# Results stored before the experts return, and the experts' rows added in DRAM by accumulating transfers, in a fused attention and mixture-of-experts layer

**Trace summary.** One profiled execution on the slowest core, in us unless ns is written; L12 is line 12 of the kernel. 1 busy time (PEld: TensorE's weight loads), 2 busy tenths in 40 slices (PEclk: granted clock), 3 DMA queues, 4 the chain that ended last, 5 costly groups with the idle time before them and its releaser, 6 DMA issues.

```text
span 218.2 us, 4961 instructions
## 1 busy us (share of the span) xinstructions
PE 206.7 (95%) x1406; PEld 180.5 (83%) x1407; DVE 148.7 (68%) x355; ACT 128.4 (59%) x305; POOL 150.0 (69%) x279
## 2 busy tenths in 40 slices
PE   4999999999999999989998899999999999999894
PEld 4787888988878799879887699998998988788893
DVE  2996969879767569797862557766665666545364
ACT  2385977877566766764784645545553445666741
POOL 3465793940288888888891149998989989886240
PEclk9999999999999999999999999999999999999999
DMA  5999999994055115511912213222322331000797
GB/s 157 292 383 321 216 277 211 141 248 189 5 128 149 37 40 126 141 40 37 228 53 73 59 54 92 77 62 82 87 76 75 85 89 49 30 0 4 207 332 232
DMA packets 26949, 28.27 MB, mean 130 GB/s; under 512 B 2579, under 2 KB 23066, under 8 KB 26288
## 3 DMA queue, kind: packets, MB, share of 16 engines
q1 hardware_dynamic: 24400, 23.77, 43.2%
q0 software_dynamic: 2528, 4.24, 6.2%
HBM read 14.28 MB, written 10.50 MB: 114 GB/s over the span
## 4 chain that ended last, share of the span: by engine, by line
PE 59%; POOL 24%; issue 5%; DVE 5%; DMA 4%; ACT 2%; POOLq 0%; SPq 0%; DVEq 0%
POOL scratch L463 16%; PE acc L1445 10%; PE big L1168 7%; PE big L1170 7%; PE big L1169 7%; POOL wel L438 6%; PE mid L1434 5%; PE acc L1228 4%; PE acc L1349 4%; PE big L1349 2%; PE mid L1296 2%; PE mid L1330 2%; PE mid L1198 2%; PE acc L1189 2%; POOL rows L447 2%
## 5 line engine op out<-in xcount | busy, mean ns | idle before, releaser
L515 POOL DMA_INDIRECT y_rows<-y,ids x47 | 47.1, 1003 | 12.2 <-issue 7.5
L463 POOL DMA_INDIRECT scratch<-rows,slot x32 | 35.1, 1096 | 17.8 <-DVE slot L744 12.7
L1349 PE MATMUL acc<-vr_all,pt 128*128 128x128 f32 x246 | 35.4, 279 | 0.6 <-ACT pt L1060 0.4
L1349 PEld LDWEIGHTS acc<-vr_all,pt 128*128 128x128 f32 x246 | 31.5, 191 | 2.0 <-issue 1.6
L889 DVE COPY eht<-mid 128x512 f32<-128x512 f32 (+1 forms) x24 | 16.3, 681 | 24.0 <-PE mid L1434 21.4
L794 DVE TENSOR_REDUCE negmax<-big 128x1 f32<-128x128 f32 (+7 forms) x32 | 23.9, 754 | 11.0 <-PE big L1317 10.6
L1060 ACT COPY pt<-mid 128x512 f32<-128x512 f32 (+3 forms) x48 | 22.8, 476 | 14.5 <-PE mid L1330 14.0
L1048 ACT ACTIVATE prob<-big,negmax 128x128 f32<-128x128 f32 (+7 forms) x32 | 23.7, 742 | 11.9 <-DVE negmax L794 11.7
L1134 ACT COPY y<-acc 128x256 f32<-128x256 f32 (+1 forms) x24 | 8.8, 367 | 35.7 <-PE acc L1445 35.7
L1445 PEld LDWEIGHTS acc<-wed,eht 128*128 128x128 f32 x188 | 24.4, 191 | 2.8 <-issue 1.0
L1445 PE MATMUL acc<-wed,eht 128*128 x188 | 25.0, 275 | 0.4 <-DVE eht L889 0.4
(11 more groups left out here) (143 smaller groups left out, 465.2 us busy)
## 6 DMA issues: line engine op xcount, KB each, us to landing
we_raw<-w_gate_up SPq DMA_DIRECT2D x4, 1024.0 KB, 10.7
scratch<-blank SPq DMA_DIRECT2D x1, 3120.0 KB, 28.7
xe<-scratch SPq DMA_DIRECT2D x24, 130.0 KB
q_raw<-qk_all SPq DMA_DIRECT2D x8, 256.0 KB, 5.1
k_raw<-qk_all SPq DMA_DIRECT2D x8, 256.0 KB, 5.1
wed<-w_down SPq DMA_DIRECT2D x1, 2048.0 KB, 32.7
expert_out<-y_rows SPq DMA_DIRECT2D x8, 256.0 KB, 4.8
out<-res SPq DMA_DIRECT2D x7, 256.0 KB, 4.3
```

What stands on the lines that cost most here:

```text
L463: pool.indirect_dma_start(scratch, bass.IndirectOffsetOnAxis(ap=slot[:, t:t + 1], axis=0), rows[:, t, :], None).then_inc(row_sent[t % FLY] ...
L515: pool.indirect_dma_start(y_rows, bass.IndirectOffsetOnAxis(ap=ids[:, t:t + 1], axis=0), y[p % NY][:, t % 2, :], None, bounds_check=NT * P ...
L1349: last = pe.matmul(weighed(b, g, r), pt[n % 2][:, cols], v, start=kb == 0 and (r == 0 or own_bank), stop=True, skip_group_check=True)
```

**Starting point.**

| | before |
|---|---|
| time, median of 3 runs | 220.41 us (219.6 to 220.43) |
| the profiled execution, its own time | 220.09 us |
| its span in the profile | 218.2 us |
| TensorE (PE) busy | 206.7 us, 95% |
| VectorE (DVE) busy | 148.7 us, 68% |
| ScalarE (ACT) busy | 128.4 us, 59% |
| GpSimd (POOL) busy | 150.0 us, 69% |
| granted clock | 1.0 |

**Reference program.**

```python
xn = _layernorm(x, axis=-1)
x = x + _L0_attn_ref(xn, w_q, w_k, w_v1, w_v2) + _L0_ffn_ref(xn, w_router, gate_up_proj, down_proj, w_gate, w_up, w_down)

# attention
scores = jnp.einsum('bqk,bsk->bqs', queries, keys) * scale        # causal
attn = jax.nn.softmax(scores, axis=-1)
return jnp.einsum('bqs,bse->bqe', attn, values)

# feed-forward
_, top_idx = jax.lax.top_k(logits, TOP_K)                          # TOP_K = 1, E = 16
scores = jax.nn.sigmoid(logits) * mask
masked_inputs = scores.T[:, :, None] * x[None, :, :]
gate, up = jnp.split(jnp.einsum('eth,ehf->etf', masked_inputs, gate_up_proj), 2, axis=-1)
expert_out = jnp.einsum('etf,efh->eth', up * jax.nn.silu(gate), down_proj)
shared = jax.nn.silu(x @ w_gate.T) * (x @ w_up.T) @ w_down.T
out = shared + expert_out.sum(axis=0)
```

**Patch.** Five of the eight groups (`EARLY`, batches 0 and 1 and the first half of batch 2) are stored to `out` as soon as their attention is added. After the last scatter GpSimd issues five transfers from DRAM to DRAM that add `y_rows` onto these stored groups; only three groups are still loaded to SBUF, and VectorE adds them. The rows of the first five groups are numbered in another order within their group, so that a block of `y_rows` lies as its block of `out`. The naming of the experts moves from the head of batch 1's second half to its end. `LATER` goes from 7 to 8: one more key block of batch 2 runs in phase C, the left-over `weigh` moves from step NP to step NP - 1 of phase D, and the order of transposes, scores and exponentials around it is altered, as is the order of a score and a `weigh` in batch 0.

```diff
@@ -206,17 +206,18 @@
         s_done, max_ready, exp_done = sem("s_done"), sem("max_ready"), sem("exp_done")
         pt_done, pt_ready, pv_done = sem("pt_done"), sem("pt_ready"), sem("pv_done")
         rden_ready, att_added, out_written = sem("rden_ready"), sem("att_added", 2), sem("out_written")
-        last_added = sem("last_added")
+        last_added, early_written = sem("last_added"), sem("early_written")
 
         xe_loaded, ids_kept, scores_kept = sem("xe_loaded", 2), sem("ids_kept"), sem("scores_kept")
         xet_done, xeh_ready, xel_ready = sem("xet_done"), sem("xeh_ready"), sem("xel_ready")
         egu_done, esg_ready, eh_ready = sem("egu_done"), sem("esg_ready"), sem("eh_ready")
         eht_done, eht_ready = sem("eht_done"), sem("eht_ready")
         ey_done, y_ready, y_sent = sem("ey_done"), sem("y_ready"), sem("y_sent", NY)
-        y_back, y_summed, last_summed = sem("y_back", 2 * B), sem("y_summed"), sem("last_summed")
+        y_back, rows_added, last_summed = sem("y_back", 2 * B), sem("rows_added"), sem("last_summed")
 
         primed = [ffn_done, *xt_done, *h_ready, *shared_added, *vr_kept, *qk_kept, s_done, k_lo_ready,
                   pv_done, pt_done, rden_ready, exp_done, pt_ready, *att_added]
+        out_rows = out.rearrange("b s e -> (b s) e")
         out_tiles = out.rearrange("b (t p) e -> p (b t) e", p=P)
         y_groups = y_rows.rearrange("(g p j) e -> g p j e", p=P, j=GT)
         x_tiles = x.rearrange("b (t p) e -> p (b t) e", p=P)
@@ -335,6 +336,13 @@
                 sp.wait_ge(k_lo_ready, FIRST + 2 * b + 2)
                 load_raw(col)
 
+            def store_early(g):
+                sp.wait_ge(att_added[g % BG], FIRST + g // BG + 1)
+                sp.dma_start(out_tiles[:, g * GT:(g + 1) * GT, :], res[:, g * GT:(g + 1) * GT, :]
+                             ).then_inc(early_written, 16)
+
+            for g in range(EARLY - 1):
+                store_early(g)
             sp.wait_ge(experts_ready, 1)
             for u in range(FLY):
                 sp.wait_ge(row_sent[u], 16 * NT // FLY)
@@ -350,6 +358,7 @@
                     sp.wait_ge(ids_kept, p - 1)
                     sp.wait_ge(scores_kept, p - 1)
                 load_rows(p * 2 * P, p % 2)
+            store_early(EARLY - 1)
             with sp.Fori(2, NP // 2) as i:
                 first_slot = [sp.snap((2 * i + q) * 2 * P) for q in range(2)]
                 used = [sp.snap(2 * i + q - 1) for q in range(2)]
@@ -361,14 +370,11 @@
             for r in range(NY):
                 sp.wait_ge(y_sent[r], 16 * SENT[r])
             sp.wait_ge(ey_done, NP)
-            for g in RETURN_ORDER:
+            for g in range(EARLY, NG):
                 t = slice(g * GT, (g + 1) * GT)
                 sp.dma_start(expert_out[:, t, :], y_groups[g]).then_inc(y_back[g], 16)
-            for g in RETURN_ORDER[:BG * (B - 1)]:
-                if g < ON_POOL:
-                    sp.wait_ge(y_summed, g + 1)
-                else:
-                    sp.wait_ge(last_summed, g - ON_POOL + 1)
+            for g in range(EARLY, BG * (B - 1)):
+                sp.wait_ge(last_summed, g - EARLY + 1)
                 store(g * GT)
             sp.wait_ge(att_added[0], FIRST + B)
             store((B - 1) * BT)
@@ -376,7 +382,8 @@
                 sp.wait_ge(last_added, t1)
                 t = slice(NT - GT + t0, NT - GT + t1)
                 sp.dma_start(out_tiles[:, t, :], res[:, t, :]).then_inc(out_written, 16)
-            sp.wait_ge(out_written, 16 * (B * BG - 1 + len(LAST_STORES)))
+            sp.wait_ge(out_written, 16 * (B * BG - 1 - EARLY + len(LAST_STORES)))
+            sp.wait_ge(rows_added, 16 * EARLY)
             sp.wait_ge(scratch_blank, 16)
 
         @block.gpsimd
@@ -428,8 +435,11 @@
                       allow_small_or_imprecise_dtypes=True).then_inc(const_made, 1)
             pool.iota(slot_first[:, :], pattern=[[P, NS]], base=0, channel_multiplier=0,
                       allow_small_or_imprecise_dtypes=True).then_inc(const_made, 1)
-            pool.iota(rows[:, :, ID].bitcast(I32).rearrange("p (g j) -> p g j", j=GT),
-                      pattern=[[GC, NG], [1, GT]], base=0, channel_multiplier=GT).then_inc(const_made, 1)
+            row_number = rows[:, :, ID].bitcast(I32).rearrange("p (g j) -> p g j", j=GT)
+            pool.iota(row_number[:, 0:EARLY, :], pattern=[[GC, EARLY], [P, GT]], base=0, channel_multiplier=1
+                      ).then_inc(const_made, 1)
+            pool.iota(row_number[:, EARLY:NG, :], pattern=[[GC, NG - EARLY], [1, GT]], base=EARLY * GC,
+                      channel_multiplier=GT).then_inc(const_made, 1)
 
             def weights_lo(t):
                 pool.wait_ge(weh_ready, ON_DVE + ((t + 1) * LOW_PIECE - 1) // (2 * FE) + 1)
@@ -516,12 +526,13 @@
                                             y[p % NY][:, t % 2, :], None, bounds_check=NT * P - 1,
                                             oob_is_err=False).then_inc(y_sent[p % NY], 16)
 
-            for g in range(ON_POOL):
-                t = slice(g * GT, (g + 1) * GT)
-                pool.wait_ge(att_added[g % BG], FIRST + g // BG + 1)
-                pool.wait_ge(y_back[g], 16)
-                pool.tensor_tensor(flat(res[:, t, :]), flat(res[:, t, :]), flat(expert_out[:, t, :]), ALU.add
-                                   ).then_inc(y_summed, 1)
+            pool.wait_ge(early_written, 16 * EARLY)
+            for r in range(NY):
+                pool.wait_ge(y_sent[r], 16 * SENT[r])
+            for g in range(EARLY):
+                same = slice(g * GC, (g + 1) * GC)
+                pool.dma_start(out_rows[same, :], y_rows[same, :], accum_op=ALU.add, max_dma_last_dim=8192
+                               ).then_inc(rows_added, 16)
 
         @block.vector
         def _(dve):
@@ -811,7 +822,7 @@
             def add_attention(b, g):
                 if b == B - 1:
                     add_returned(b * BG + g)
-                    dve.wait_ge(last_summed, b * BG + g - ON_POOL + 1)
+                    dve.wait_ge(last_summed, b * BG + g - EARLY + 1)
                 last_half = isinstance(b, int) and b == B - 1 and g == 1
                 dve.wait_ge(rden_ready, FIRST + b + 1)
                 if not last_half:
@@ -846,12 +857,10 @@
                 row_max(b, BT - 1)
                 if not first:
                     add_attention(b - 1, 1)
-                if b == 1:
-                    name_experts()
 
             def second_half(b, following):
                 if b == B - 1:
-                    for g in range(ON_POOL, BG * (B - 1)):
+                    for g in range(EARLY, BG * (B - 1)):
                         add_returned(g)
                 if b == B - 2 and following is not None:
                     for i in range(GT, BT - 1):
@@ -872,6 +881,8 @@
                     row_max(following, i)
                     if i < BT - 3:
                         weights_lo(3 * b + i + 2)
+                if b == 1:
+                    name_experts()
 
             def between(p):
                 if p == 4:
@@ -1084,9 +1095,10 @@
 
             def second_half(b, following):
                 if b == B - 2 and following is None:
-                    for n in range(GT + 1, LATER + 1):
+                    for n in range(GT + 1, LATER):
                         keep_pt(b, n)
                     rows_hi(0, 0)
+                    keep_pt(b, LATER)
                     rows_hi(1, 1)
                     return
                 if b == B - 2:
@@ -1094,6 +1106,7 @@
                     for n in range(LATER + 2, STEPS):
                         keep_pt(b, n)
                         exp(following, GT + n - LATER - 2)
+                    exp(following, BT - 2)
                     return
                 if following is not None:
                     split_q_hi(following, 0)
@@ -1322,9 +1335,9 @@
                 g = 0 if n < GT else 1
                 pe.wait_ge(pt_ready, FIRST + b * STEPS + max(n - 1, 0))
                 if b == B - 2 and n == LATER + 1:
+                    pe.wait_ge(eht_ready, NP)
+                if b == B - 2 and n == LATER + 2:
                     pe.wait_ge(xel_ready, NP)
-                if b == B - 2 and n == LATER + 2:
-                    pe.wait_ge(eht_ready, NP)
                 for r in range(c0 // P, GT):
                     pe.wait_ge(exp_done, FIRST + b * BT + g * GT + r + 1)
                     last = pe.transpose(mid[n % 2][:, r * P:(r + 1) * P],
@@ -1372,17 +1385,18 @@
                     scores(b, GT + 2)
                 for n in range(GT):
                     transposes(b, n + 1)
+                    weigh(b, n)
                     if first and n == 0:
                         scores(b, GT + 3)
-                    weigh(b, n)
 
             def second_half(b, following):
                 if b == B - 2 and following is None:
                     for n in range(GT, LATER):
-                        transposes(b, n + 1)
                         if n == LATER - 1:
```

(14 more changed lines are left out.)

**Forecast.** TensorE was taken to bound the kernel nearly everywhere and set its end; -1.4 - 0.4 + 0.6 = -1.2 us, with accumulations just hidden, led to a forecast of 219.3 us, range 217.9 to 222.8 us.

**Effect.** Slower: a run takes 0.91% more time than it did.

| | before | changed |
|---|---|---|
| time, median of 20 runs each | 220.00 us | 221.75 us |
| ratio to before | | 1.0091, 95% interval 1.0071 to 1.0111 |
| the profiled execution, its own time | 220.09 us | 222.03 us |
| its span | 218.2 us | 220.0 us |

The change made the kernel slower by 0.9%, about 2.0 us; 219.3 us had been forecast. The ratio goes by all fast runs and not by the medians alone, which differ by 1.75 us. The last matmul ends 0.6 us later than before, and the span 1.7 us later. These are the page's DMA issues of the changed kernel, and the timeline of its last stores, beside the earlier trace rows.

The account below looks back on a forecast made before the run.

Parts of the forecast that it names:

- the accumulations were taken to be hidden: At the kernel's end, five accumulating transfers (1.28 MB) start about 202.4 us and end at 210 to 214 us, just hidden.
- the limit of 217 us: At the kernel's end, the accumulating transfers must land by about 217 us.
- the sum: Over TensorE's chain, -1.4 us, -0.4 us and +0.6 us were added up to -1.2 us.
- the gain of the new order: In phases C to E, reordered TensorE work was to save 1.2 us net.
- a key block of the attention: One key block of batch 2 leaves phase E: transposes 0.44 us and a weighing 0.95 us, -1.4 us.
- a weighing put into a gap: In step NP - 1, the left-over weighing covers part of TensorE's 1.05 us wait for the hidden copy, -0.4 us.
- a later start of the phase of the experts: The block in phase C, only partly hidden, holds second row transposes and ScalarE's table load back by 0.6 us.
- The early stores were taken to have room: The early stores of returned groups fall into phases whose transfers have room; no time was charged.
- Taking the returned groups off removes no term of the chain: Returned groups are added beside TensorE's chain, so taking them off VectorE and GpSimd removes no term of it.
- the slower kernel: Accumulation on fewer engines or under 90 GB/s lands after 217 us; at 70 GB/s, 223.5 us; chance of slower 0.28.

**Why the prediction was wrong.**

**The main cause of the loss is the adding in DRAM.** With `accum_op` left out of the five transfers, and nothing else changed, the kernel took 219.87 us, beside 221.83 us for the changed kernel and 219.84 us for the kernel before on the same chip. In the profiles, 1.31 MB of accumulating transfers held the 16 DMA engines for 52.8% of 14 us; the same bytes as plain copies from the same queue held them for 25.4%. That is a factor of 2.1.

The Trainium skill, page "Collectives: The Full Stack", section "The bandwidth ceiling: the fold count and why AG ≠ RS ≠ AR", explains why in a ring of four ranks a ReduceScatter runs at half the rate of an AllGather, which only copies: the add needs two source reads. It gives a measured ratio of 1.93. The trace of these transfers agrees in size, with 2.1; that the second read is the reason no run here shows.

**The first step that failed: the accumulations were taken to be hidden.** Each was priced at a load and a store; they were to start at 202.4 us, to be over at 210 to 214 us, and to be harmless up to about 217 us. They were issued from 204.2 us, as the last scatter of the experts' results landed 1.3 us late and GpSimd issued them 0.6 us behind it. They took 12.0 us from first issue to last landing, 7.6 us each at the median, and the last landed at 216.2 us. That is later than forecast, yet within the limit of 217 us, and the kernel was slower all the same. So the limit was wrong too, as two consequences were in no term of the sum:

- GpSimd's closing drain ends after them. It was over 3.5 us behind the last landing, at 219.7 us, and the barrier that ends the program waited for it, 1.2 us longer than before. Without the adding the last transfer landed at 212.5 us, the drain ended at 216.0 us, and SyncE's wait at the barrier was 0.2 us, as before. With an eighth of the rows in each of the same five transfers the drain also ended at 216.0 us, and the kernel measured 1.0015 of before (0.9992 to 1.0037), against 1.0091.
- The stores beside them take longer. The two 256 KB stores issued at 207 and 209 us took 8.4 to 9.5 us to land, against 4.6 to 5.9 us with plain copies (4.3 us at the median before). They had landed by 217.5 us and so didn't set the end themselves. The last stores of all did: in a second profile of the changed kernel they kept SyncE waiting 2.3 us, against 1.3 us with plain copies.

The second is two queues on the same engines. The Trainium skill, page "DMA: Bandwidth & Descriptors", section "Issuing engines are not separate DMA queues", says that transfers issued by different engines run on the same 16 DMA engines and interleave. The trace agrees: SyncE's stores lengthened when GpSimd's transfers were made slower.

**The second step that failed: the gain of the new order.** The sum gave -1.2 us: -1.4 us for a key block of the attention (its transposes and its weighing) that leaves the last phase, -0.4 us for a weighing put into a gap, and +0.6 us for a later start of the phase of the experts. Instead the last matmul ended 0.6 us later than before, not 1.2 us earlier. In the profiles this 1.8 us is the larger part of the miss; the barrier's 1.2 us is the rest. Two terms were mis-sized:

- The start came 1.4 us late, not 0.6 us. With all other changes left out, the move of the key block alone delayed the experts' first scatter by 0.75 us and the new order as a whole by 1.0 us.
- Behind that start 0.85 us was won, not 1.8 us, and about the same (0.85 to 0.9 us) in every profile with the key block moved. A new piece stands in the chain of waits, from 199.0 to 201.05 us: TensorE waits there for VectorE's maximum (0.97 us) and ScalarE's exponential, where it worked through before.

Even with the adding gone the forecast gain wasn't there: 0.9986 (0.9956 to 1.0016) was measured, and -1.2 us would be 0.9945.

**The early stores were taken to have room, and that isn't shown.** In the kernel that kept the old order and had only the early stores and the accumulating transfers, the first sorted rows were transposed at 118.76 us and not at 117.78 us, and the last matmul ended 1.0 us late; it measured 1.0050 (1.0021 to 1.0079). In the seven profiles with early stores these rows were transposed between 118.2 and 119.1 us, in the four without between 117.7 and 118.0 us. Four of the five stores leave at 104 to 113 us, when the last sorted rows are being written. But the rows' arrival also varies among kernels with the same stores, and the stores weren't measured by themselves, so their part is argued.

**"Taking the returned groups off removes no term of the chain" doesn't hold as it stands.** With the key block moved and every group still returned through SBUF, the last matmul ended at 214.9 us, no later than before, but the span was 219.1 us: the last stores took 2.6 and 3.0 us to land (before, 2.1 and 2.0 us), with the DMA engines moving 336 GB/s and not 288 when they were issued. The return traffic sets the end together with the matmuls. The new order alone measured 1.0064 (1.0043 to 1.0085), and with the light returns of GpSimd's plain copies 0.9986. That the order loses by delaying the returns fits both, but the profile of the order alone accounts for 0.4 us of its 1.4 us only.

**What was right, and what was luck:** the danger was looked for in the right place, the accumulating transfers. But the slower kernel was tied to a landing after 217 us at under 90 GB/s, and to 223.5 us, which lay outside the forecast's own range. They landed at 216.2 us, 1.31 MB (five times 256 KB, put at 1.28 MB in the forecast) in 12.0 us or 109 GB/s, and the kernel took 221.75 us. That this lies within the range of 217.9 to 222.8 us is owed to its width: the change went the other way.

**Open:** the same five transfers took up to 11.0 us, and the kernel 1.0140 of before, when only the naming of the experts was put back; the late naming by itself measured 1.0014 (0.9984 to 1.0044). And with plain copies issued by SyncE, where nothing is added either, the kernel still measured 1.0045 (1.0024 to 1.0065): the experts' first scatter came 1.8 us late there, against 1.2 us with GpSimd's copies, and the last matmul 0.9 us late, against 0.3 us. Why kernels with the same order start that phase 0.6 us apart, no run says.

**What to carry to other kernels.**

A transfer that adds in DRAM isn't a store that happens to add: here it held the DMA engines twice as long as a copy, so price it so, and look at which stores share the engines with it. Near the end of a kernel, follow every engine to the closing barrier: one that issued late transfers can be held there after its last busy instruction, where no busy row shows it, and the deadline for a late transfer lies that much earlier. And when work is moved out of the last phase, ask what chain of small steps it had been hiding, and whether the transfers at the end start later for it.

**What was not expected of the hardware.**

- GpSimd's closing drain is long in every kernel here, 7.8 to 15.0 us. Where GpSimd had no late transfers, in five kernels, it ended 6.5 to 6.6 us after the engine's last instruction (210.7 to 217.3 us in the kernel before). Behind late transfers of 256 KB it ended 3.5 us after the last landing (216.2 to 219.7 us; 212.5 to 216.0 us with plain copies), and with an eighth of the bytes 4.5 us after it (211.5 to 216.0 us), 6.9 us after the last instruction.
- Issuing one accumulating transfer took GpSimd 1380 ns at the median, for 256 KB (944 to 1982) and for 32 KB (1365 ns) alike, and one plain copy 491 ns.
